# One wait per slice on TensorE, a fifteenth narrow slice, and scattered stores spread over four steps

### Which function is being tuned?

```python
x = x + attention(layernorm(x))          # elu(q)+1, elu(k)+1, linear attention, 16 heads
y = layernorm(x)
gates = softmax(y @ gating_w)
topk_w, topk_idx = top_k(gates, 2)       # weights normalised
buf = buf.at[flat_e, pos_scatter].set(y[flat_t], mode='drop')
h = maximum(einsum('ecd,edh->ech', buf, w1) + b1, 0)
out_e = einsum('ech,ehd->ecd', h, w2) + b2
x = x + scatter_add(out_e[flat_e, pos_gather] * w_eff)
```

### Which lines change?

The four parts of the second batch's stores go in steps 2, 3, 4 and 5 after the batch's routing step, where parts 0 and 1 went together in step 3. The first layer of slice 14 has a narrow form of 320 columns as slices 0 to 13 have. In a tile's loop, TensorE waits for the second layer's weights and hidden rows (`hidden_ready`) once per slice, ahead of the branches, where it waited in `fourth_block` and again in `three_blocks`.

```diff
-        SCATTERS = ((3, 4, 5, 6), (3, 3, 4, 5))
+        SCATTERS = ((3, 4, 5, 6), (2, 3, 4, 5))
...
-        TRIMMED = 14
+        TRIMMED = 15
...
             def fourth_block(e, g, n):
 
-                hidden_ready(e, g, n)
                 ins = block_product(n, Y_ORDER[0])
...
             def three_blocks(e, g, n):
 
-                hidden_ready(e, g, n)
                 for h in Y_ORDER[1:]:
...
             def second_layer(e, g, n):
 
+                hidden_ready(e, g, n)
                 fourth_block(e, g, n)
                 three_blocks(e, g, n)
 
             def tile(e, g, t, threes, whole, short):
 
                 for s in range(MC + LAG):
+                    if s >= LAG:
+                        hidden_ready(e, g, s - LAG)
                     with pe.If(t >= threes):
```

### Where does the old version spend its time?

One profiled execution on the slowest core, in us unless ns is written; L12 is line 12 of the kernel. 1 busy time (PEld: TensorE's weight loads), 2 busy tenths in 40 slices (PEclk: granted clock), 3 DMA queues, 4 the chain that ended last, 5 costly groups with the idle time before them and its releaser, 6 DMA issues.

```text
span 2109.1 us, 30823 instructions
## 1 busy us (share of the span) xinstructions
PE 1986.5 (94%) x10114; PEld 1731.1 (82%) x10115; DVE 1025.7 (49%) x1857; ACT 630.5 (30%) x977; POOL 796.9 (38%) x972
## 2 busy tenths in 40 slices
PE   8999999999999898999899999998989989989987
PEld 8899999898878797788777787887878878878876
DVE  5467788677334542472344432623435426235332
ACT  4434434353223321241123212411223224123211
POOL 2123345457535423523541505135224242350441
PEclk9999999999999999999999999999999999999998
DMA  7145554363205410440233304402233143043121
GB/s 194 62 143 161 162 154 146 91 210 106 48 16 150 95 21 19 107 121 16 40 66 103 75 1 109 114 20 40 54 95 90 17 117 101 14 103 107 34 40 20
DMA packets 150990, 178.30 MB, mean 85 GB/s; under 512 B 38288, under 2 KB 92688, under 8 KB 150928
## 3 DMA queue, kind: packets, MB, share of 16 engines
q1 hardware_dynamic: 120560, 134.16, 20.7%
q0 software_dynamic: 30368, 43.35, 11.9%
HBM read 124.33 MB, written 53.11 MB: 84 GB/s over the span
## 4 chain that ended last, share of the span: by engine, by line
PE 87%; issue 5%; another core or an unknown queue 3%; DVE 2%; POOL 1%; ACT 1%; DMA 0%; DVEq 0%; SPq 0%; POOLq 0%; ACTq 0%
PE bank L1665 17%; PE bank L1668 16%; PE bank L1669 16%; PE pair_v L1665 7%; PE pair_v L1668 7%; PE pair_v L1669 7%; PE pair_o L1669 5%; PE pair_o L1665 4%; PE pair_o L1668 4%; PE bank L1824 1%; PE pair_v L1920 1%; PE pair_o L1920 1%; PE bank L1675 0%; ACT h L870 0%
## 5 line engine op out<-in xcount | busy, mean ns | idle before, releaser
L1158 DVE CAST h_hi<-h 128x512 fp32r<-128x512 f32 x320 | 141.1, 441 | 896.9 <-ACT h L870 803.4
L698 POOL DMA_INDIRECT out_dram<-ys,tab_s x80 | 135.5, 1694 | 794.7 <-DVE ys L1151 731.2
L665 POOL DMA_INDIRECT xg<-normed,quad_rows x304 | 299.3, 985 | 103.4 <-issue 86.9
L1668 PE MATMUL bank<-w_lo,h_hi 128*128 128x512 f32 x752 | 300.3, 399 | 9.9 <-issue 9.7
L1665 PE MATMUL bank<-w_hi,h_hi 128*128 128x512 f32 x752 | 298.0, 396 | 10.1 <-issue 9.8
L1669 PE MATMUL bank<-w_hi,h_lo 128*128 128x512 f32 x752 | 298.6, 397 | 8.6 <-issue 8.4
L870 ACT ACTIVATE h<-bank,b_cur 128x512 f32<-128x512 f32 x160 | 110.2, 689 | 614.1 <-PE bank L1669 394.3
L870 ACT ACTIVATE h<-pair_v,b_cur 128x512 f32<-128x512 f32 x160 | 110.2, 689 | 523.2 <-PE pair_v L1669 371.3
L1665 PE MATMUL bank<-et_hi,w_hi 128*128 128x384 f32 (+2 forms) x640 | 235.0, 367 | 11.9 <-ACT h L870 6.7
L1665 PE MATMUL pair_v<-et_hi,w_hi 128*128 128x384 f32 (+2 forms) x640 | 229.4, 358 | 10.4 <-issue 6.3
L1669 PE MATMUL bank<-et_hi,w_lo 128*128 128x384 f32 (+2 forms) x640 | 232.2, 363 | 4.4 <-issue 4.4
(11 more groups left out here) (292 smaller groups left out, 3738.7 us busy)
## 6 DMA issues: line engine op xcount, KB each, us to landing
w_raw<-L_ffn_w_dram SPq DMA_DIRECT2D x128, 512.0 KB, 3.8
xb<-_attn_hidden_states_dram SPq DMA_DIRECT2D x32, 256.0 KB, 3.1
xr<-_attn_hidden_states_dram SPq DMA_DIRECT2D x32, 256.0 KB, 3.3
out_dram<-x SPq DMA_DIRECT2D x32, 256.0 KB
normed<-x1n SPq DMA_DIRECT2D x32, 256.0 KB
x_quads<-xn SPq DMA_DIRECT2D x21, 256.0 KB
xn<-x_quads SPq DMA_DIRECT2D x21, 256.0 KB, 3.9
a_quads<-at SPq DMA_DIRECT2D x21, 256.0 KB, 2.3
```

The lines of the kernel that those rows point to most:

```text
L665: nc.gpsimd.indirect_dma_start(out=xg[:, h, P * a:P * (a + 1)], out_offset=None, in_=normed_quads, in_offset=bass.IndirectOffsetOnAxis(ap= ...
L698: nc.gpsimd.indirect_dma_start(out=out, out_offset=bass.IndirectOffsetOnAxis(ap=tab_s[:, h, 0:1].bitcast(I32), axis=0), in_=ys[:, h, :], i ...
L1158: ve_.tensor_copy(h_hi[:, mm % 4, :], h32[:, mm % 2, :]).then_inc(h_split_hi, 1)
L1668: mm_(out_, lh, rl, start=False, stop=False, skip_group_check=shared)
```

### What were the times without the change?

| | before |
|---|---|
| median of 3 runs | 2115.2 us |
| the profiled execution's own time | 2110.7 us |
| its span | 2109.1 us |
| TensorE matmuls busy | 1986.5 us (94%) |
| VectorE busy | 1025.7 us (49%) |
| GpSimd busy | 796.9 us (38%) |
| ScalarE busy | 630.5 us (30%) |
| mean granted TensorE clock | 0.966 |
| chain that ended last: TensorE, "issue" | 87%, 5% |

### What happened to the run time?

The edit hardly moved the run time (+0.44%).

The kernel became slower: 2122.62 us (median, 2118.83 to 2127.70) against 2113.41 us of the kernel before, run again beside it (2110.13 to 2115.34). The ratio is 1.0044, 95% interval 1.0033 to 1.0056, which is 7 to 12 us. The profiled execution took 2123.78 us, its span is 2122.2 us, against 2109.1 us before; the mean granted clock is 0.966 in both.

What follows compares the result with a forecast made beforehand. The prediction took TensorE, busy 94% of the span, to bound the kernel. Its terms, +5 us for the wait, -0.7 us for the narrow slice and about 0 for the stores, gave about 4 us slower: 2118 us, range 2106 to 2129.

Steps and rivals of the forecast that it cites:

- The third slice of a narrow tile: At a narrow tile's third slice TensorE waits some 0.1 us, then 0.3 us in branches: 13 x 0.4, about 5 us.
- The later slices: Slices after a tile's third have two further stretches of products between hidden rows and wait, and lose nothing.
- The stores: Second batch's stores move into idle time of GpSimd; TensorE doesn't wait for them there; about 0.
- The fifteenth narrow slice: First layer one sixth shorter, 0.35 us, in only two tiles of the 320-column kind: saves about 0.7 us.
- The other side: Fewer loop instructions shorten TensorE's issue loss by 0.7 us in 19 tiles: 13 us go, about 2106 us; faster 0.18.
- The outcome held most likely: Whole kernel's time within 0.3%: chance 0.47, against 0.35 for slower and 0.18 for faster.

### Why was the prediction right in direction and sum, and wrong in its parts?

**The main cause of the slower time is the early wait of TensorE, ahead of a slice's branches and first layer, at the third slice of the 13 narrow tiles.** With the early wait, in all slices, as the only change the kernel took 1.0072 of before (1.0058 to 1.0085), 15 us more. With the stores and the narrow slice alone it took 0.9979, 0.21% less than before. In the profiles, the narrow tiles take 13.9 us more than before from their start to slice 6 (282.6 against 268.7 us), and with the third slice's wait put back these 13.9 us are gone.

**The third slice of a narrow tile: right in mechanism, too small.** The prediction said that at the third slice only one first layer lies between the hidden rows and the wait, so that TensorE waits 0.1 us and then works through its branches for an estimated 0.3 us: 13 tiles of 0.4 us, about 5 us. In the trace after, 0.74 us pass between the end of the split that the wait asks for and the next matmul, and the second layer begins 0.9 to 1.0 us later per tile, 1.59 us in the two tiles of 320 columns, whose first layers are shorter: 13.6 us, not 5. With this one slice's wait put back behind the first layer, the time fell from 1.0044 to 1.0004 of before, 8.5 us.

The estimate of 0.3 us was worked out from no row, and no run shows it. Rows that bear on it stood in the trace of before, VectorE and TensorE at the start of another narrow tile:

```profile
698.91 2.50 DVE L1140 TENSOR_TENSOR et_lo<-xq,et_hi 128x512 fp32r<-128x512 f32 x4 [0.70 <-ACT et_hi L850]
```
```profile
701.47 0.44 PE L1665 MATMUL bank<-et_hi,w_hi 128*128 128x384 f32 x1 [1.13 <-DVE et_lo L1140]
```

There the wait stands behind the branches, right ahead of the matmul, and the matmul starts 0.06 us after the release (701.41, then 701.47). So 0.74 against 0.06 us is what the place of the wait makes; how the 0.74 us divide between branches, registers and further waits the trace does not say.

The Trainium skill, page "Advanced Engine Details and Errata", section "Control Flow Timing", gives about 108 ns for a compare and branch. By that, the two branches that a 384-row slice passes would make an estimated 0.2 us; the trace has 0.74 us from release to matmul, with the registers and the further waits of the first layer in it, and the trace decides.

**The later slices: wrong where an engine stops.** "Later slices have two further stretches of products between them and lose nothing" holds while the engines run evenly. Once per tile they don't: TensorE stops for several microseconds and its products reach ScalarE late. The relu is then the last to come, and the early wait puts the split (1.1 us) and the time from the release to the matmul (0.65 us) behind it: 2.52 us from the relu's start to the next first layer, against 0.74 us. With the third slice's wait already late, putting those of slices 6 to 9 (counted from 0) late too brought the ratio from 1.0004 to 0.9961; with those of slices 11 to 14 late instead it stayed at 1.0005. The prediction took its slack from undisturbed slices. In the change as a whole this cost hardly shows: from slice 6 to slice 11 the narrow tiles took 379.1 us with it and 381.3 us without any early wait, in one profile each. It came out (388.8 us) once the third slice's wait was late, which fits that putting that one back won 8.5 us and not 13.9; why the two costs do not add up stays open.

**The stores: wrong.** The prediction gave them about 0, since the records were ready at 385.70 and TensorE didn't wait for the stores. Spread over four steps they made the kernel 0.31% faster by themselves (0.9956 to 0.9981, 4 to 9 us). TensorE did wait 3.1 us, until 407.13, for VectorE's work on the attention state, and VectorE had waited for a product that the trace has ended at 400.36, until 404.03, during the eight stores in a row. That the spread stores gain is shown; how eight stores in a row delay TensorE's results is not.

**The fifteenth narrow slice: right.** 0.7 us were forecast for two tiles. The timed runs can't resolve it (0.9979 with it, 0.9969 without, with overlapping intervals); in the profiles the narrow tiles' stretch from slice 11 to slice 15 is 214.8 us in the five kernels with it and 215.5 us in the three without, 0.7 us.

**The other side, fewer instructions shortening the stops by 0.7 us in each of 19 tiles: it did not come.** Waits named "issue" on TensorE over the second stage add up to 81.5 us before and 95.2 us after, in rows of more than 0.15 us idle; 5.4 us of the 95.2 are the new waits at the third slices, and without them it is still not less. Two kernels with the same number of instructions, but early waits in other slices, differed by 9 us, so the number alone does not decide.

So the forecast of 4 us slower came near the measured 9 us (7 to 12) by luck: a wait costed at a third of its price (5 for 13.9 us) and stores costed at nothing (for -6.6 us) have opposite signs. With the 0.7 us of the narrow slice the measured parts make 6.6 us. The outcome held most likely, within 0.3%, was not the one that came: it is 0.44%.

### What carries over to other kernels?

A wait is cheap where it stands last before the instruction that needs it: here 0.06 us passed from the release to the matmul. Moved ahead of the branches it cost 0.65 to 0.74 us, each time that TensorE really waited. Count the shortest distance between producer and wait, which is at the start of a tile, and not the distance in the steady state.

Look also at slices in which an engine stops for other reasons: there the slack of the others is gone, and an order of waits that is free elsewhere is paid for (2.52 us from the relu to the next first layer, against 0.74 us). Such costs need not add up: of the 13.9 us that one wait cost, putting it back won 8.5 us.

### What did the runs show of the hardware that was not expected?

ScalarE was idle in the loop's tiles, mostly once or twice in each, for up to 18 us ("remote", no instruction named), in all kernels, about when TensorE stopped. In the kernel before, one of these in the timelines of TensorE and ScalarE:

```profile
954.33 0.33 PE L1669 MATMUL bank<-et_hi,w_lo 128*128 128x384 f32 x1
```
```profile
965.24 0.69 ACT L870 ACTIVATE h<-bank,b_cur 128x512 f32<-128x512 f32 x1 [14.03 <-remote]
```

This relu reads the product whose last matmul is the first row: recorded as ended at 954.66, 10.6 us before the relu. In each of the loop's 19 tiles two or three relus start over 1 us after the recorded end of their product, the latest 4 to 15 us after it, while the median of all 320 is 0.04 us. So ScalarE did not stop by itself; it waited for TensorE, and in a stop TensorE's recorded ends do not tell when its results are there.

TensorE's own stops come in pieces of about 0.7 us or multiples of it, from one matmul's start to the next: in the kernel before, 59 of the 81 waits named "issue" in the second stage belong to steps of 0.7, 1.4 or 2.1 us. In the kernel with the stores and the narrow slice alone,

```profile
1385.49 0.40 PE L1665 MATMUL bank<-w_hi,h_hi 128*128 128x512 f32 x1 [0.37 <-issue]
1386.88 0.39 PE L1668 MATMUL bank<-w_lo,h_hi 128*128 128x512 f32 x1 [0.99 <-issue]
1388.28 0.40 PE L1669 MATMUL bank<-w_hi,h_lo 128*128 128x512 f32 x1 [1.01 <-issue]
1389.71 0.59 PE L1665 MATMUL pair_o<-w_hi,h_hi 128*128 128x512 f32 x1 [1.03 <-issue]
```

the steps are 1.39, 1.40 and 1.43 us. The second stage's first tile, which the program has ahead of the loop and without branches, has no such wait in any of the eight kernels; each of the 19 tiles in the loop has some, together 1 us or more. The Trainium skill, page "Runtime: NRT & Kernel Launch", section "Instruction fetch mechanics", says that a taken branch whose target lies outside the window of loaded instructions has to wait for a fetch. Stops once per loop round, and none ahead of the loop, would fit that, but no run here shows what TensorE waited for.
